# Two small embedding tables are picked by one-hot products instead of gathers, in a DLRM tower with feature interactions

### Which function is being tuned?

```python
# 27 tables of 128 columns; tables 2, 7, 8, 9, 13 and 26 have 1000 rows, the others 1250 to 125000
e = jnp.stack([tbl_0[ids[:, 0]], ..., tbl_26[ids[:, 26]]], axis=1)        # 2048 x 27 x 128
interactions = jnp.einsum('bfd,bgd->bfg', e, e)
flat_interactions = interactions[:, _TRIU_I, _TRIU_J]                      # 351 pairs
z = jnp.concatenate([e.reshape(B, -1), flat_interactions], axis=1)
h = jnp.concatenate([z, dense_ctx], axis=1)                                # 3456 + 351 + 16 = 3823
h = jnp.maximum(h @ W_top1 + b_top1, 0.0)                                  # 512
h = jnp.maximum(h @ W_top2 + b_top2, 0.0)                                  # 256
y = h @ W_top3
```

### What was edited?

Tables 2 and 7 (1000 rows each) are loaded once, as 125 partitions of 8 rows, and split into high and low halves. For each pair of tiles (256 samples) and each of the two tables, VectorE compares the ids, broadcast over 125 partitions, with the row numbers and writes one-hot columns, two blocks of 125 x 256 at a time; TensorE multiplies the halves of the table with them, 8 blocks x 2 halves x 2 tables = 32 products with 256 columns, into the PSUM bank `picks`. Their result is already transposed. It is split once per pair. The other 25 features are gathered as before, in chunks of 4, 4, 4, 4, 3, 3, 3. To find room, `embT` has one buffer instead of two, `h1` shares `prod32`, the second layer writes in `misc`, and `extra` and `h1T` halves share a buffer. TensorE's program runs tiles 3 to 14 in a loop over pairs (`over_pairs`); the other engines stay unrolled.

```diff
+PICKED = [2, 7]
+GATHERED = [f for f in range(FEATURES) if f not in PICKED]
+ORDER = GATHERED + PICKED
+GATHERS = len(GATHERED)
+SIZES = [4, 4, 4, 4, 3, 3, 3]
+CHUNK = max(SIZES)
+CHUNKS = [list(range(sum(SIZES[:q]), sum(SIZES[:q + 1]))) for q in range(len(SIZES))]
+assert sum(SIZES) == GATHERS
 NQ = len(CHUNKS)
+ROWS = 1000
+ROW_BLOCKS = 8
+K_ROWS = ROWS // ROW_BLOCKS
+HOT_BLOCKS = 2
+TABLE_HOTS = ROW_BLOCKS // HOT_BLOCKS
+HOTS = len(PICKED) * TABLE_HOTS
+PAIR = 2 * P
...
+def over_pairs(engine, body):
+
+    for t in range(3):
+        body(tile_of(t), tile_of(t - 1) if t else None, t)
+    with engine.Fori(2, TILES // 2) as i:
+        before = Tile(i * 2 - 2, 0, i - 1)
+        odd = Tile(i * 2 - 1, 1, i - 1)
+        even = Tile(i * 2, 0, i)
+        body(odd, before, 3)
+        body(even, odd, 4)
+    body(tile_of(TILES - 1), tile_of(TILES - 2), TILES - 1)
+    body(None, tile_of(TILES - 1), TILES)
...
+        table_hi = [sb(f"table_hi{k}", [K_ROWS, ROW_BLOCKS, DIM], F32R) for k in range(len(PICKED))]
+        table_raw, table_lo = [], []
+        for k in range(len(PICKED)):
+            at = -(-nc.sbuf_base // align) * align
+            sb(f"table_area{k}", [P, ROW_BLOCKS * DIM + align // 4])
+            table_raw.append(nc.alloc_sbuf_tensor_at(f"table_raw{k}", [K_ROWS, ROW_BLOCKS, DIM], F32, offset=at))
+            table_lo.append(nc.alloc_sbuf_tensor_at(f"table_lo{k}", [K_ROWS, ROW_BLOCKS, DIM], F32R, offset=at))
+        row_number = sb("row_number", [K_ROWS, ROW_BLOCKS])
+        pick_ids_sb = [sb(f"pick_ids_sb{k}", [K_ROWS, PAIR], I32) for k in range(len(PICKED))]
+        hot = [sb(f"hot{b}", [K_ROWS, HOT_BLOCKS, PAIR], F32R) for b in range(2)]
+        pick_hi = sb("pick_hi", [P, len(PICKED) * PAIR], F32R)
+        pick_lo = sb("pick_lo", [P, len(PICKED) * PAIR], F32R)
...
-        second = pb("second")
+        picks = pb("picks")
...
+            def load_pick_ids(pair, k):
+                if pair >= 1:
+
+                    sp.wait_ge(hot_ready, ((pair - 1) * HOTS + (k + 1) * TABLE_HOTS) * HOT_BLOCKS)
+                sp.dma_start(pick_ids_sb[k][:, :], pick_ids[pair, k].partition_broadcast(K_ROWS)
+                             ).then_inc(pick_ids_loaded[k], 16)
+
             sp.dma_start(ids_sb[:, :], ids[:, :]).then_inc(ids_loaded, 16)
+            for k in range(len(PICKED)):
+                load_pick_ids(0, k)
+                sp.dma_start(table_raw[k][:, :, :], picked_tables[k].rearrange("(p b) d -> p b d", b=ROW_BLOCKS)
+                             ).then_inc(table_loaded[k], 16)
...
+            def split_table(k):
+                act.wait_ge(table_loaded[k], 16)
+                nc.scalar.copy(table_hi[k][:, :, :], table_raw[k][:, :, :]).then_inc(table_hi_ready, 1)
+
+            def pick_halves_hi(pair):
+                act.wait_ge(hot_used, (pair + 1) * HOTS)
+                if pair >= 1:
+
+                    act.wait_ge(pick_multiplied, 2 * pair)
+                nc.scalar.copy(pick_hi[:, :], picks[:, :]).then_inc(pick_hi_ready, 1)
...
+            def make_hot(pair, g):
+
+                k, part = divmod(g, TABLE_HOTS)
+                count = pair * HOTS + g
+                if count == 0:
+                    dve.wait_ge(numbered, 1)
+                if part == 0:
+                    dve.wait_ge(pick_ids_loaded[k], 16 * (pair + 1))
+                if count >= 2:
+
+                    dve.wait_ge(hot_used, count - 1)
+                for b in range(HOT_BLOCKS):
+                    row = part * HOT_BLOCKS + b
+                    nc.vector.tensor_scalar(hot[g % 2][:, b, :], pick_ids_sb[k][:, :], row_number[:, row:row + 1],
+                                            None, ALU.is_equal).then_inc(hot_ready, 1)
+
+            def pick_halves_lo(pair):
+                dve.wait_ge(pick_hi_ready, pair + 1)
+                nc.vector.tensor_tensor(pick_lo[:, :], picks[:, :], pick_hi[:, :].bitcast(F32),
+                                        ALU.subtract).then_inc(pick_lo_ready, 1)
+
+            def pick_raw(tile):
+                if tile.parity == 1:
+
+                    dve.wait_ge(gram_ready, tile.t)
...
-                if q == 0 and n >= 2:
-
-                    dve.wait_ge(gram_ready, tile.t - 1)
+                if q == 0 and n >= 1:
+
+                    dve.wait_ge(gram_ready, tile.t)
                 f0 = CHUNKS[q][0]
                 nc.vector.tensor_copy(
-                    embT_v[tile.parity][:, :, f0:f0 + count],
+                    embT[:, :, f0:f0 + count],
...
-                before = {0: [products_by_sample, extras], 1: [extras_lo], 3: [h1_lo], 4: [last_layers]}
+                before = {0: [products_by_sample, extras], 1: [extras_lo], 3: [h1_lo], 5: [last_layers]}
+                pair = n // 2
+                if n == 0:
+                    split_table(0)
+                    for g in range(TABLE_HOTS):
+                        make_hot(0, g)
+                    split_table(1)
+                    make_hot(0, TABLE_HOTS)
+                    make_hot(0, TABLE_HOTS + 1)
                 for q in range(NQ):
                     if n == 0:
                         split_weights(2 * q)
@@ -372,6 +496,16 @@
                     if prev is not None:
                         for work in before.get(q, []):
                             work(prev, n)
+                            if work is products_by_sample and tile is not None and tile.parity == 1:
+                                pick_raw(tile)
+                    if tile is not None and tile.parity == 0:
+                        if q < HOTS - NQ + 1:
+                            make_hot(pair, NQ - 1 + q)
+                        if q == 3:
+                            pick_halves_lo(pair)
+                            pick_raw(tile)
+                    elif tile is not None and pair + 1 < TILES // 2 and q < NQ - 1:
+                        make_hot(pair + 1, q)
...
+            def pick_rows(pair, g, n):
+
+                k, part = divmod(g, TABLE_HOTS)
+                if n == 0:
+                    pe.wait_ge(table_lo_ready, k + 1)
+                elif g == 0:
+
+                    pe.wait_ge(pick_lo_ready, pair)
+                    pe.wait_ge(pick_raw_ready, 2 * pair)
+                pe.wait_ge(hot_ready, (pair * HOTS + g + 1) * HOT_BLOCKS)
+                into = picks[:, k * PAIR:(k + 1) * PAIR]
+                for b in range(HOT_BLOCKS):
+                    row = part * HOT_BLOCKS + b
+                    nc.tensor.matmul(into, table_hi[k][:, row, :], hot[g % 2][:, b, :], start=row == 0, stop=False)
+                    last = nc.tensor.matmul(into, table_lo[k][:, row, :], hot[g % 2][:, b, :], start=False,
+                                            stop=row == ROW_BLOCKS - 1)
+                last.then_inc(hot_used, 1)
+
+            def multiply_picks(prev, n):
+                if n == 1:
+                    pe.wait_ge(w_lo_ready, (FEATURES + 1) // 2)
+                pe.wait_ge(pick_lo_ready, prev.pair + 1)
+                for k in range(len(PICKED)):
+                    part = slice(k * PAIR + prev.parity * P, k * PAIR + (prev.parity + 1) * P)
+                    hi_passes(acc[prev.parity][:, :], pick_hi[:, part], w_hi[:, GATHERS + k, :],
+                              w_lo[:, GATHERS + k, :], False)
+                    last = lo_pass(acc[prev.parity][:, :], pick_lo[:, part], w_hi[:, GATHERS + k, :], False)
+                last.then_inc(pick_multiplied, 1)
...
                     pe.wait_ge(w_lo_ready, W_PAIRS)
-                else:
-
-                    pe.wait_ge(h2_ready, prev.t)
-                pe.wait_ge(h1T_hi_ready, prev.t + 1)
+
+                pe.wait_ge(h1T_lo_ready, prev.t + 1)
                 blocks = range(HIDDEN_BLOCKS)
                 parts = [slice(x * P, (x + 1) * P) for x in blocks]
                 for x in blocks:
-                    hi_passes(second[:, :H2], h1T_hi[:, parts[x]], w2_hi[:, x, :], w2_lo[:, x, :], x == 0)
-                pe.wait_ge(h1T_lo_ready, prev.t + 1)
+                    hi_passes(misc[:, :H2], second_hi[:, parts[x]], w2_hi[:, x, :], w2_lo[:, x, :], x == 0)
                 for x in blocks:
-                    last = lo_pass(second[:, :H2], h1T_lo[:, parts[x]], w2_hi[:, x, :], x == HIDDEN_BLOCKS - 1)
+                    last = lo_pass(misc[:, :H2], second_lo[:, parts[x]], w2_hi[:, x, :], x == HIDDEN_BLOCKS - 1)
                 last.then_inc(second_ready, 1)
...
             def step(tile, prev, n):
+                if n == 0:
+                    for g in range(NQ - 1):
+                        pick_rows(0, g, n)
                 if prev is not None:
-
-
                     products(prev, n)
-                    multiply_rows(prev, NQ - 2, n - 1, start=HALF_CHUNK)
+                    multiply_rows(prev, NQ - 1, n - 1)
                 if tile is not None:
                     transpose_rows(tile, 0, n)
                 if prev is not None:
-                    multiply_rows(prev, NQ - 1, n - 1, stop=HALF_CHUNK)
```

(103 more changed lines are left out.)

20 lines of the change are left out of this document (10 added, 10 removed).

### What does the profiler show before the change?

The page is one execution under the profiler, slowest core; times in us unless marked ns, Lnnn a source line. Parts: engine busy times, 40 slices in busy tenths (PEclk is TensorE's granted clock), DMA queues, the critical chain, the costliest instruction groups (busy, mean ns, idle before and its releaser), DMA issues.

```text
span 572.7 us, 14123 instructions
## 1 busy us (share of the span) xinstructions
PE 497.3 (87%) x6273; PEld 399.0 (70%) x6273; DVE 218.9 (38%) x387; ACT 117.3 (20%) x194; POOL 414.7 (72%) x438
## 2 busy tenths in 40 slices
PE   0765999989898989989898898999999898988976
PEld 0554887877676867768686686877777686776855
DVE  2754343433332434324343343343433243343322
ACT  2542212111111211112121111212121031211101
POOL 6777777777777777777777777777777777777720
PEclk9987999999999999989999899999999999999998
DMA  6665122212221212122121212122221212222210
GB/s 228 214 228 131 52 57 53 57 53 56 53 56 52 56 52 56 52 54 55 52 58 51 58 51 56 52 55 54 52 57 52 57 52 55 53 56 53 53 28 1
DMA packets 18843, 38.24 MB, mean 67 GB/s; under 512 B 7248, under 2 KB 7776, under 8 KB 18784
## 3 DMA queue, kind: packets, MB, share of 16 engines
q0 software_dynamic: 13824, 28.34, 18.9%
q1 hardware_dynamic: 4960, 9.01, 4.8%
HBM read 37.31 MB, written 0.01 MB: 65 GB/s over the span
## 4 chain that ended last, share of the span: by engine, by line
POOL 57%; issue 20%; PE 18%; DMA 4%; POOLq 0%; ACT 0%; DVE 0%; DVEq 0%
POOL rows L211 57%; PE gram L437 4%; PE acc L403 4%; PE acc L407 4%; PE acc L404 4%; DMA rows<-table,ids_sb 3%; PE trans L399 2%; DMA ids_sb<-ids 0%; PE misc L450 0%; POOLq L209 0%; POOLq L84 0%; PE second L403 0%; PE misc L472 0%; PE second L407 0%; PE second L404 0%
## 5 line engine op out<-in xcount | busy, mean ns | idle before, releaser
L211 POOL DMA_INDIRECT rows<-table,ids_sb x432 | 414.0, 958 | 134.1 <-issue 129.2
L403 PE MATMUL acc<-w_hi,emb_hi 128*128 128x512 f32 x432 | 187.2, 433 | 0.0
L404 PE MATMUL acc<-w_lo,emb_hi 128*128 128x512 f32 x432 | 174.4, 404 | 1.1 <-issue 1.1
L407 PE MATMUL acc<-w_hi,emb_lo 128*128 128x512 f32 x432 | 174.1, 403 | 0.0
L315 DVE TENSOR_TENSOR emb_lo<-trans,emb_hi 128x512 fp32r<-128x512 f32 (+1 forms) x112 | 75.0, 669 | 146.2 <-ACT emb_hi L232 145.8
L399 PE MATMUL trans<-ident,rows 128*128 128x128 f32 x432 | 70.4, 286 | 42.1 <-DMA rows<-table,ids_sb 41.9
L232 ACT CAST emb_hi<-trans 128x512 fp32r<-128x512 f32 (+1 forms) x112 | 64.0, 571 | 202.9 <-PE trans L399 202.2
L407 PEld LDWEIGHTS acc<-w_hi,emb_lo 128*128 128x128 f32 x432 | 83.5, 193 | 20.2
L399 PEld LDWEIGHTS trans<-ident,rows 128*128 128x128 f32 x432 | 52.5, 146 | 64.4 <-DMA rows<-table,ids_sb 42.9
L404 PEld LDWEIGHTS acc<-w_lo,emb_hi 128*128 128x128 f32 x432 | 84.1, 195 | 14.8 <-issue 1.4
L403 PEld LDWEIGHTS acc<-w_hi,emb_hi 128*128 128x128 f32 x432 | 83.9, 194 | 14.1
(11 more groups left out here) (36 smaller groups left out, 213.1 us busy)
## 6 DMA issues: line engine op xcount, KB each, us to landing
w_raw<-weights SPq DMA_DIRECT2D x16, 512.0 KB, 4.4
rows<-table,ids_sb POOLq DMA_INDIRECT x432, 2.5
ids_sb<-ids SPq DMA_DIRECT2D x1, 216.0 KB, 2.5
b_sb<-b SPq DMA_DIRECT2D x1, 128.0 KB, 4.8
w_sb<-w SPq DMA_DIRECT2D x1, 128.0 KB, 6.5
dense_sb<-dense SPq DMA_DIRECT2D x1, 128.0 KB, 7.9
out<-y_rows SPq DMA_DIRECT2D x1, 8.0 KB, 1.4
```

Of the source, the lines that this page charges most:

```text
L211: nc.gpsimd.indirect_dma_start(rows[:, f, :], None, tables[f], bass.IndirectOffsetOnAxis(ap=ids_sb[:, tile.t * FEATURES + f:tile.t * FEATU ...
L403: nc.tensor.matmul(into, hi, weight_hi, start=first, stop=False)
L404: nc.tensor.matmul(into, hi, weight_lo, start=False, stop=False)
L407: return nc.tensor.matmul(into, lo, weight_hi, start=False, stop=final)
```

### What were the times without the change?

| | |
|---|---|
| time, median of 3 runs | 573.0 us (572.68 to 574.53) |
| the profiled execution | 574.61 us, span 572.7 us |
| TensorE (PE) busy | 497.3 us, 87% of the span, 6273 matmuls |
| GpSimd (POOL) busy | 414.7 us, 72% |
| VectorE (DVE), ScalarE (ACT) busy | 218.9 us (38%), 117.3 us (20%) |
| mean granted TensorE clock | 0.975 of full |

### What did the forecast say?

The prediction took TensorE, at some 33.3 us per tile, to replace GpSimd's gathers as the bound. It summed 573 - 6 + 5 + 5 + 5 = 582, less about 4, to 578 us, range 561 to 590.

### Faster or slower?

The edit cost 3.9% of the run time.

The changed kernel takes 595.49 us (median of 4 runs, 593.31 to 597.44) beside 573.76 us for the kernel before on the same chip (572.68 to 574.68): ratio 1.0392, 95% interval 1.0363 to 1.0422. The profiled execution spans 595.0 us, 22.3 us more than the 572.7 us of before.

What follows compares the result with a forecast made beforehand.

Steps and rivals of the forecast that it cites:

- the guessed 5 us for the loop: TensorE's loop over pairs: five jumps back, 1 us of instruction refill assumed for each, 5 us added.
- TensorE's 31.65 us per tile: TensorE before the change, waiting for no gather: 392 matmuls in a tile, 2.1 us under the gathers' pace.
- 27 gathers at 1.25 us: GpSimd's row gathers set the pace before, 33.75 us per tile; the 25 left need 31.25 us.
- some 33.3 us per tile: TensorE after the change: 1.9 us more for one-hot products, about 0.25 us less for transposes; it sets the pace.
- The one-hot products start 0.12 us apart: TensorE's 32 added 256-column products per pair of tiles, spaced like the second layer's: 1.9 us per tile.
- the tables at the start: Start of the kernel: 1 MB of tables loads ahead of the weights, about 5 us added.
- the one-hot columns fit in VectorE's idle time: VectorE (DVE): making the one-hot columns fits in its idle time, with no term in the sum.
- The 5 us for the first tiles: First 3 tiles, at TensorE's own pace before: 1.65 us more each, 5 us added.
- 0.4 a step: Steady tiles: 14 steps gain 0.4 us each as TensorE's pace replaces the gathers', 6 us saved.
- the last step and the end: End of the kernel: the last tile no longer waits for its last gather, about 4 us saved.
- The way to the other side: TensorE's small products: stalls in the 31.65 us shrink by 1 us per tile through loop or new order, giving 562 us.

Runs made afterwards that it cites:

- both cheap loops: The changed kernel with 65 extra transposes at TensorE's start, 556.84 us; the kernel before with only TensorE's program turned into the loop over pairs, 573.62 us.
- the dear ones: The changed kernel's loop as it is, 595.49 us; with 20 extra transposes at the start, 594.49 us; with its loop body rotated, 593.55 us.

### Why was the prediction wrong?

The forecast was 578 us with a range of 561 to 590; 595.49 us were measured. The direction (slower) was right, but by luck: without the guessed 5 us for the loop the forecast was no change at all (573 us), and without the loop the changed kernel is faster than before.

**The main cause.** TensorE's instructions come from memory in pieces of 256, one packet of the instruction queue each. In the changed kernel the loop's body (1676 instructions) lies across 8 such pieces, and such a loop is fetched from memory again in each pass: 9 packets between any two jumps, and 3.4 to 4.0 us for each branch back. This costs 38.7 us against the same kernel with the same loop 130 instructions further on, where it lies in 7 pieces, moves no packet between the first jump and the end of the last pass, and jumps in 0.2 us (595.49 against 556.84 us; 65 idle transposes at the start are all the difference). It costs 25.9 us against the kernel with TensorE unrolled (569.56 us). A shift by 40 instructions, which leaves the loop across 8 pieces, changed nothing (594.49 us). What no run separates from the number of pieces is the place of the loop's head, which was early in its piece in both cheap loops and late in the dear ones. Without this the change makes the kernel faster: 0.993 of the time before unrolled, 0.969 with the loop in 7 pieces.

**Where the 38.7 us lie.** The small products are the 256 matmuls per tile of `gram`, 27 columns each. Between those of tile 2 and those of tile 14, TensorE needs 421.9 us in the changed kernel and 383.3 us in the shifted one. Of this difference of 38.6, the ten steps after the first jump, five behind a jump and five not, bear 37.4: the small products right after a jump take 8.00 instead of 3.95 us (5 x 4.05 = 20.2), those of the other tiles 4.97 instead of 3.75 (6.1), the rest of a tile after a jump 30.47 instead of 28.87 (8.0), and the rest of the other tiles, which in four of five cases ends at a jump, 27.65 instead of 27.04 (3.0). The first term is two stalls of 1.8 to 3.2 us in each of the five groups, where the next pieces are not there yet. The third is the clock: after these stalls 3 to 8 products in a row with 512 columns start 0.43 us apart instead of 0.23, and the granted clock of 71 us is 0.95 instead of 1.00. The fourth is what TensorE still waits for the branch, 0.5 to 1.1 us before the first small product behind a jump.

**The step that failed: "The loop gives TensorE five jumps back; I assume 1 us of refill for each, 5 us, a guess that no row supports".** The term was mis-sized by a factor of five: 5.2 us per jump against the unrolled kernel, 7.7 us against a loop that stays on chip. Its mechanism was short as well: the step counts one short refill at the jump, and the runs show the whole body fetched again in every pass, which stalls the small products and lowers the clock. Whether a loop pays this at all depends on where it lies, which the prediction did not ask. The profile of before had the hint. Its small products stalled at "issue" once per tile, for 23.1 us in all, and its instruction queue moved 49 packets; a wait for nothing that the profile shows, at the densest instructions of the kernel, asks for a look at that queue. I took those stalls as a fixed part of TensorE's 31.65 us per tile.

**What held.** That 27 gathers at 1.25 us set the pace and 25 would need less: GpSimd left the chain, and its gathers waited 48.5 us for TensorE. That TensorE would need some 33.3 us per tile: in the fastest unrolled run (563.91 us) tiles 3 to 14 took 65.6 us a pair, 32.8 each. The one-hot products start 0.12 us apart, and leaving out 24 of the 32 took 2.8 us off a pair of tiles at an equal clock, which is 24 x 0.117. That the tables at the start cost about 5 us: the last block of weights is cut into halves 5.7 us later (52.36 instead of 46.63 us), and the first small product starts 4.7 us later. That the one-hot columns fit in VectorE's idle time: from 57 to 575 us no one-hot product waited for them.

**What came out right by luck.** The sum without the loop's term was 573 us, and the unrolled kernel took 569.56, but its terms did not all hold. The 5 us for the first tiles, which were to run 1.65 us slower each, are not there: from tile 0 to tile 2 the fastest unrolled run took 66.2 us, 2.8 less than before. The steady tiles gained 10.3 us over twelve steps of that run, where the forecast had 0.4 a step, and the last step and the end gained 2 where 4 were put down.

**The way to the other side** was named, with 562 us: that part of TensorE's 31.65 us is stalls at the small products, and that the loop or the new order takes 1 us per tile of them away. The loop does this where it lies in 7 pieces, and then gives more, 556.84 us.

**What fell on the way.** That a jump is dear because it lands on small products: with the body rotated, the stall came before the transposes behind the jump instead (10.0 us in four jumps) and the kernel took 593.55 us. That any such loop costs 5 us a jump: the kernel before, with only the loop added, took 573.62 us (ratio 1.001, 0.9985 to 1.0035), moved no instructions in 250 us and had no stall behind its jumps; it gained nothing because its tiles wait for 27 gathers. That waits against registers cost the time: both loops that stay on chip have them.

The Trainium skill, "Runtime: NRT & Kernel Launch", section "Instruction fetch mechanics", says that TensorE's instruction memory holds 2048 instructions and is refilled in blocks of 16 KiB, 256 instructions; the packets of 16 KB and the stalls every 256 instructions agree. 2048 would be 8 blocks, and the traces have eight on chip together: with the loop in 7 pieces TensorE left it at 499.3 us and was over 100 instructions into the piece behind it before the next packet moved at 503.7 us, the last having moved at 162.7. The same section says that a jump whose target is not in the current two pages forces a fetch of the target; the loops of seven pieces here jump back over six pieces with no stall and no packet, and the measurement decides.

### What carries over to other kernels?

Before an engine's program is turned into a loop, count the instructions of a pass and the 256-instruction pieces that it touches, not only its length: here 7 were free and 8 cost 7.7 us a jump, and 45 idle transposes decided between them. Read from a trace where the edges lie; here it was at 193 + 256 k of the kernel's own instructions. "issue" in front of the densest instructions of an engine was here the sign that its instructions came too slowly; the instruction queue's packet count (20 against 64 here) says at a glance whether a loop stays on chip. And a loop pays only where the engine sets the pace: the same loop gave nothing while gathers did.

### What was not expected of the hardware?

- TensorE keeps the body of a loop of 1613 and of 1676 instructions on chip if it touches 7 pieces of 256: no packet on the instruction queue in 250 us. At 8 pieces touched it fetched 9 packets between any two jumps. Eight pieces do fit at once, the seven of the loop and the one behind it (the piece behind ran without a new packet in both cheap loops). So the likely reading is that the piece behind the loop, fetched ahead, takes the place of the loop's first when the loop itself has eight. The ninth packet of a pass and the branch of 3.4 to 4.0 us fit this; no run shows which piece was given up.
- A loop can run faster than straight code (556.84 against 569.56 us): 128 small products with their weight loads are 256 instructions in about 2 us, and unrolled kernels stall there by 0.6 to 2.6 us in nearly every tile; loops that stay on chip do not.
- The stalls in the small products behind a jump (1.8 to 3.2 us, two in a tile) were followed by half the granted clock, in which 512-column products start 0.43 us apart. That made 8 of the 38.7 us.
